# Perceiver layers: the value and output weights of the self attention joined into one matrix on chip

### What does this kernel compute?

```python
qkv = hidden_states @ c_attn_w + c_attn_b
Q, K, V = jnp.split(qkv, 3, axis=2)
attn_scores = jnp.einsum('bse,bte->bst', Q, K) * SCALE
Q_cam, K_cam, V_cam = (Q[:, :, :D_K], K[:, :, :D_K], V[:, :, :D_K])      # D_K = 128
base_A = jax.lax.stop_gradient(jax.nn.softmax(jnp.einsum('bsd,btd->bst', Q_cam, K_cam) * SCALE, axis=-1))
layer_weight = jax.nn.sigmoid(cam_w0[0] + cam_w1[0] * LAYER_DEPTH)
cam_ctx = jnp.einsum('bst,btd->bsd', base_A, V_cam)
cam_bias = jnp.einsum('bsd,btd->bst', jnp.tanh(cam_ctx * cam_gate), K_cam)
cam_bias = cam_bias * (SCALE * layer_weight)
final_attn = jax.nn.softmax(attn_scores + cam_bias, axis=-1)
context = jnp.einsum('bst,bte->bse', final_attn, V)
output = context @ c_proj_w + c_proj_b
```

### What was edited?

The value weights and the output matrix are multiplied on chip once (`join`), and the product, split in high and low f16, stands behind the 128 camera columns of the value weights: the value product now gives 128 camera columns and 256 columns that are already projected. The mix then gives the output itself, in one product, and the copy of the mix and the output product (`keep_mix`, `output`) are gone. The bias of the values is sent through the output matrix once (`join_bias`) and added to the output bias, on which GpSimd's bias additions now wait. The weighted camera part is added to the first half of the queries on VectorE, so the second scores take two products in place of three. The additions to the residual move one place ahead in the last steps.

```diff
--- before.py
+++ after.py
@@ -37,7 +37,9 @@
 ROUND = 1.5 * 2.0 ** 23
 BIG = 3.0e38
 F8_MAX = 240.0
-L0_LOADS = 10
+QKV0 = 2 * D + P
+WIDE_V = P + D
+L0_LOADS = 12
...
@@ -278,17 +280,18 @@
 
 
     m, a = g.m, g.a
-    raw = own.enter_context(nc.sbuf_tensor("raw_attn", [P, CC, 3 * D], F32))
+    raw = own.enter_context(nc.sbuf_tensor("raw_attn", [P, CC, QKV0], F32))
     loaded, stepped = g.sem("attn_loaded"), g.sem("attn_stepped")
 
     def load(eng):
         eng.dma_start(raw[:], a["l0_attn_w"]).then_inc(loaded, 16)
-        for dst, name in ((m.attn_proj, "l0_proj_w"), (m.qk_bias, "l0_qk_bias"), (m.cam_gate, "l0_gate_vec")):
+        for dst, name in ((m.attn_proj, "l0_proj_w"), (m.attn_wv_t, "l0_wv_t"), (m.v_column, "l0_v_column"),
+                          (m.qk_bias, "l0_qk_bias"), (m.cam_gate, "l0_gate_vec")):
             eng.dma_start(dst[:], a[name]).then_inc(g.l0_loaded, 16)
-        for dst, name in ((m.v_bias, "l0_v_bias"), (m.proj_bias, "l0_proj_bias"), (m.cam_w0, "l0_w0"),
+        for dst, name in ((m.v_bias[:, 0:P], "l0_v_bias"), (m.proj_bias, "l0_proj_bias"), (m.cam_w0, "l0_w0"),
                           (m.cam_w1, "l0_w1"), (m.ln_weight, "l0_ln_weight")):
             n = dst.shape[1]
-            eng.dma_start(dst[:], a[name].rearrange("(a n) -> a n", a=1).broadcast_to([P, n]))\
+            eng.dma_start(dst if n == P else dst[:], a[name].rearrange("(a n) -> a n", a=1).broadcast_to([P, n]))\
                 .then_inc(g.l0_loaded, 16)
         eng.dma_start(m.mask[:], a["pair_mask"]).then_inc(g.l0_loaded, 16)
         eng.dma_start(m.ident_h[:], a["ident_h"]).then_inc(g.l0_loaded, 16)
...
@@ -1062,15 +1064,17 @@
     normed = [g.sem(f"sa_normed{w}") for w in range(2)]
     turned, turn_kept = g.sem("sa_turned"), g.sem("sa_turn_kept")
     cam_done, cam_tanh, cam_kept = g.sem("sa_cam_done"), g.sem("sa_cam_tanh"), g.sem("sa_cam_kept")
-    mixed, mix_kept = g.sem("sa_mixed"), g.sem("sa_mix_kept")
-    out_done, added, biased = g.sem("sa_out"), g.sem("sa_added"), g.sem("sa_biased")
+    mixed, added, biased = g.sem("sa_mixed"), g.sem("sa_added"), g.sem("sa_biased")
+    joined, joined_hi, joined_lo = g.sem("sa_joined"), g.sem("sa_joined_hi"), g.sem("sa_joined_lo")
+    bias_joined, bias_ready, cleared = g.sem("sa_bias_joined"), g.sem("sa_bias_ready"), g.sem("sa_cleared")
...
-    v_bank, out_bank = g.bank[1][:, 0:D], g.bank[5][:, 0:D]
+    v_bank, out_bank = g.bank[1][:, 0:WIDE_V], g.bank[5][:, 0:D]
+    join_bank = g.bank[4][:].rearrange("p (c n) -> p c n", c=CC)
+    bias_bank = g.bank[5][:, D:2 * D]
     score_bank = [g.bank[2][:, w * P:(w + 1) * P] for w in range(2)]
     turn_bank = g.bank[3][:, 0:2 * P].rearrange("p (w n) -> p w n", w=2)
     cam_bank = g.bank[4][:, 0:P]
-    mix_bank = g.bank[7][:, 0:D].rearrange("p (c n) -> p c n", c=CC)
     DRAIN = TILES
 
     def has(t):
@@ -1081,8 +1085,9 @@
         return slice(0 if has(i - 1) else 1, 2 if has(i - 3) else 1)
 
     def gpsimd(pool):
+        nc.gpsimd.memset(m.v_bias[:, P:WIDE_V], 0.0).then_inc(cleared, 1)
         ln.rstd(pool, 3)
-        pool.wait_ge(g.l0_loaded, 16 * L0_LOADS)
+        pool.wait_ge(bias_ready, 1)
         for q in range(2):
             rows = slice(q * TH, (q + 1) * TH)
             pool.wait_ge(ln.normed, (q + 1) * TH)
@@ -1104,9 +1109,11 @@
 
     def project_v(pe, i):
         wait(pe, v_kept, i)
+        if i == 0:
+            pe.wait_ge(joined_lo, 1)
         factors = []
         for c in range(CC):
-            ws = [w[:, c, 2 * D:3 * D] for w in (m.attn_w_hi, m.attn_w_lo)]
+            ws = [w[:, c, 2 * D:QKV0 + D] for w in (m.attn_w_hi, m.attn_w_lo)]
             factors += split_factors(m.xt_hi[:, c, i, :], m.xt_lo[:, c, i, :], *ws)
         accumulate(nc, v_bank, factors).then_inc(v_done, 1)
 
@@ -1129,41 +1136,48 @@
         if has(t):
             pe.wait_ge(cam_kept, t + 1)
             mine = qk[t % RING]
-            accumulate(nc, score_bank[1], [(mine[:, 0, :], mine[:, 2, :]), (mine[:, 1, :], mine[:, 3, :]),
+            accumulate(nc, score_bank[1], [(mine[:, 1, :], mine[:, 3, :]),
                                            (cam[t % 2][:], mine[:, 2, :])]).then_inc(scored[1], 1)
 
     def context(pe, t):
         pe.wait_ge(turn_kept, t + 1)
         pe.wait_ge(v_kept, t + 1)
         wait(pe, cam_tanh, t)
+        if t == 0:
+            pe.wait_ge(joined_lo, 1)
         nc.tensor.matmul(cam_bank, v[t % RING][:, 0:P], probs_t[:, 0, :],
                          start=True, stop=True).then_inc(cam_done, 1)
 
     def mix(pe, t):
         pe.wait_ge(turn_kept, t + 3)
-        wait(pe, mix_kept, t)
-        for c in range(CC):
-            mm = nc.tensor.matmul(mix_bank[:, c, :], v[t % RING][:, c * P:(c + 1) * P], probs_t[:, 1, :],
-                                  start=True, stop=True)
-        mm.then_inc(mixed, 1)
-
-    def output(pe, t):
-        pe.wait_ge(mix_kept, t + 1)
         if t == 0:
             pe.wait_ge(prep.meant, 1)
+            pe.wait_ge(bias_ready, 1)
         wait(pe, added, t)
-        accumulate(nc, out_bank, [(ctx_t[:, c, :], m.attn_proj[:, c, :])
-                                  for c in range(CC)]).then_inc(out_done, 1)
+        nc.tensor.matmul(out_bank, probs_t[:, 1, :], v[t % RING][:, P:WIDE_V], start=True, stop=True).then_inc(mixed, 1)
+
+    def join(pe):
+        pe.wait_ge(g.l0_loaded, 16 * L0_LOADS)
+        for k in range(CC):
+            mm = accumulate(nc, join_bank[:, k, :], [(m.attn_wv_t[:, c, k * P:(k + 1) * P], m.attn_proj[:, c, :])
+                                                     for c in range(CC)])
+        mm.then_inc(joined, 1)
+
+    def join_bias(pe):
+        accumulate(nc, bias_bank, [(m.v_column[:, c, :], m.attn_proj[:, c, :])
+                                   for c in range(CC)]).then_inc(bias_joined, 1)
 
     def tensor(pe):
         project_qk(pe, 0)
-        project_v(pe, 0)
+        join(pe)
         for i in range(DRAIN):
             if i:
                 turn(pe, i)
             score(pe, i)
             if has(i + 1):
                 project_qk(pe, i + 1)
+            if i == 0:
+                project_v(pe, 0)
             if has(i - 1):
                 context(pe, i - 1)
             if has(i - 3):
@@ -1171,12 +1185,11 @@
             if has(i + 1):
                 project_v(pe, i + 1)
             if i == 0:
+                join_bias(pe)
                 prep.sum_rows(pe)
             if i == 2:
                 for k in (2, 3):
                     ln.transpose(pe, k)
-            if has(i - 3) and has(i + 1):
-                output(pe, i - 3)
 
     def softmax_exp(act, w, t, i):
         act.wait_ge(maxed[w], t + 1)
@@ -1199,15 +1212,15 @@
         wait(act, scored[1], t - 1)
         nc.scalar.activation(cam[t % 2][:], cam_bank, ACT.Tanh, scale=m.cam_gate[:]).then_inc(cam_tanh, 1)
 
-    def keep_mix(act, t):
-        act.wait_ge(mixed, t + 1)
-        wait(act, out_done, t)
-        nc.scalar.activation(ctx_t[:], mix_bank, ACT.Copy).then_inc(mix_kept, 1)
+    def joined_high(act):
+        act.wait_ge(joined, 1)
+        nc.scalar.activation(m.attn_w_hi[:, :, QKV0:QKV0 + D], join_bank, ACT.Copy).then_inc(joined_hi, 1)
 
     def scalar(act):
         act.wait_ge(weighed, 1)
         nc.scalar.activation(sig[:], layer_weight[:], ACT.Exp, scale=-1.0).then_inc(weighed, 1)
         prep.size_of(act, 2)
+        joined_high(act)
         for i in range(DRAIN):
             if i:
                 keep_turn(act, i)
...
@@ -1250,10 +1261,20 @@
 
     def weigh_cam(dve, t):
         dve.wait_ge(cam_tanh, t + 1)
-        nc.vector.tensor_scalar(cam[t % 2][:], cam[t % 2][:], layer_weight[:], None, ALU.mult).then_inc(cam_kept, 1)
+        nc.vector.scalar_tensor_tensor(cam[t % 2][:], cam[t % 2][:], layer_weight[:], qk[t % RING][:, 0, :],
+                                       ALU.mult, ALU.add).then_inc(cam_kept, 1)
+
+    def joined_low(dve):
+        dve.wait_ge(joined_hi, 1)
+        nc.vector.tensor_tensor(m.attn_w_lo[:, :, QKV0:QKV0 + D], join_bank, m.attn_w_hi[:, :, QKV0:QKV0 + D],
+                                ALU.subtract).then_inc(joined_lo, 1)
+
+    def keep_bias(dve):
+        dve.wait_ge(bias_joined, 1)
+        nc.vector.tensor_tensor(m.proj_bias[:], bias_bank, m.proj_bias[:], ALU.add).then_inc(bias_ready, 1)
 
     def add(dve, t):
-        dve.wait_ge(out_done, t + 1)
+        dve.wait_ge(mixed, t + 1)
         dve.wait_ge(biased, 2)
         nc.vector.tensor_tensor(m.x[:, t, :], m.x[:, t, :], out_bank, ALU.add).then_inc(added, 1)
 
@@ -1270,7 +1291,7 @@
         ln.variance(dve, 3)
         dve.wait_ge(weighed, 4)
         keep_qk(dve, 0)
-        keep_v(dve, 0)
+        joined_low(dve)
         for i in range(DRAIN):
             if has(i - 2):
                 dve.wait_ge(scored[1], i - 1)
@@ -1279,11 +1300,15 @@
                 softmax_max(dve, 1, i - 2)
             if i == 1:
                 prep.means(dve)
+                keep_bias(dve)
             invert(dve, 0, i)
```

(49 more changed lines are left out.)

### What did one profiled run look like?

The page is one execution under the profiler, slowest core; times in us unless marked ns, Lnnn a source line. Parts: engine busy times, 40 slices in busy tenths (PEclk is TensorE's granted clock), DMA queues, the critical chain, the costliest instruction groups (busy, mean ns, idle before and its releaser), DMA issues. The chain is left out here.

```text
span 740.7 us, 15816 instructions
## 1 busy us (share of the span) xinstructions
PE 675.4 (91%) x5517; PEld 453.4 (61%) x5517; DVE 583.6 (79%) x1142; ACT 421.8 (57%) x1324; POOL 384.9 (52%) x340
## 2 busy tenths in 40 slices
PE   8998999997576799999997999799999999999987
PEld 4674676796244454444444776477777777776754
DVE  4568889766888766676767898988888898889787
ACT  2668787555677322322357885355656566665675
POOL 1502855291355153344685553556666778767312
PEclk9999999999989699999999999999999999999999
DMA  8564000300000324410000000023422212121001
GB/s 240 146 201 180 1 2 2 97 7 0 1 2 0 90 86 114 165 37 1 25 19 1 2 2 1 22 65 101 140 85 59 64 46 66 45 65 24 1 8 51
DMA packets 33606, 41.96 MB, mean 57 GB/s; under 512 B 15104, under 2 KB 23296, under 8 KB 32640
## 3 DMA queue, kind: packets, MB, share of 16 engines
q1 hardware_dynamic: 32304, 39.95, 18.1%
q10 hardware_dynamic: 1232, 1.11, 0.5%
HBM read 40.00 MB, written 1.05 MB: 55 GB/s over the span
## 5 line engine op out<-in xcount | busy, mean ns | idle before, releaser
L2469 POOL TENSOR_TENSOR ra_direct<-ra_direct,ra_crossed 128x512 f32<-128x512 f32 x64 | 81.1, 1268 | 71.3 <-DVE ra_crossed L2655 71.0
L2655 DVE SCALAR_TENSOR_TENSOR ra_crossed<-bank,ra_bias,ra_sin 64x512 f32<-64x512 f32 x128 | 96.0, 750 | 1.9
L1871 POOL TENSOR_TENSOR r_turned<-r_times_a,r_times_b 128x1024 f32<-128x1024 f32 x24 | 56.4, 2348 | 65.6 <-DVE r_times_b L2093 65.6
L852 POOL TENSOR_TENSOR c_probs<-c_probs,c_inverse 128x512 f32<-128x512 f32 x32 | 33.2, 1039 | 58.3 <-DVE c_inverse L879 58.3
L2604 ACT ACTIVATE ra_probs_t<-bank 64x256 f32<-64x256 f32 x64 | 24.2, 378 | 63.5 <-PE bank L2543 63.1
L2612 ACT ACTIVATE ra_probs<-ra_masked,ra_neg_max 128x64 f32<-128x64 f32 x128 | 42.9, 336 | 17.8 <-DVE ra_neg_max L2675 17.5
L2179 POOL TENSOR_TENSOR ra_w_lo<-ra_raw,ra_w_hi 128x768 f16<-128x768 f32 x32 | 52.7, 1646 | 0.0
L816 ACT ACTIVATE c_probs<-bank,c_neg_max 128x128 f32<-128x128 f32 x128 | 45.6, 384 | 11.5 <-DVE c_neg_max L870 11.4
L58 PE MATMUL bank<-xt_hi,ra_w_hi 128*128 128x512 f16 x128 | 49.3, 385 | 0.9 <-PEq L1815 0.9
L58 PE MATMUL bank<-xt_hi,ra_w_lo 128*128 128x512 f16 x128 | 49.0, 383 | 0.0
L58 PE MATMUL bank<-xt_lo,ra_w_hi 128*128 128x512 f16 x128 | 49.0, 383 | 0.0
(11 more groups left out here) (313 smaller groups left out, 2204.3 us busy)
## 6 DMA issues: line engine op xcount, KB each, us to landing
ra_raw<-l_attn_w_dram SPq DMA_DIRECT2D x32, 384.0 KB, 3.0
wq<-l_wq_dram SPq DMA_DIRECT2D x16, 256.0 KB, 3.5
wo<-l_wo_dram SPq DMA_DIRECT2D x16, 256.0 KB, 3.9
wkcq<-l_wkcq_dram SPq DMA_DIRECT2D x16, 192.0 KB, 3.1
ra_wo<-l_attn_wo_dram SPq DMA_DIRECT2D x1, 2048.0 KB, 10.6
wqr<-l_wqr_dram SPq DMA_DIRECT2D x16, 96.0 KB, 3.1
x_res<-x_dram ACTq DMA_DIRECT2D x4, 256.0 KB, 4.6
wkv<-l_wkv_dram SPq DMA_DIRECT2D x16, 64.0 KB, 2.8
```

What stands on the lines that cost most here:

```text
L852: nc.gpsimd.tensor_tensor(out=probs[u][:, at, :], in0=probs[u][:, at, :], in1=inverse[u][:, at].unsqueeze(2).broadcast_to([P, HP, L]), op= ...
L1871: nc.gpsimd.tensor_tensor(out=turned[k % 3][:], in0=times_a[k % 2][:], in1=times_b[k % 2][:], op=ALU.add).then_inc(rotated, 1)
L2469: nc.gpsimd.tensor_tensor(out=direct[e][k][:], in0=direct[e][k][:], in1=crossed[k][:], op=ALU.add).then_inc(roped, 1)
L2655: ins = nc.vector.scalar_tensor_tensor(dst[out_lo:out_lo + rows].rearrange("p t (b s) -> p (t b) s", b=2), src[lo:lo + rows], bias[e][lo:l ...
```

### How long did it take before?

| what | value |
| --- | --- |
| three runs | 739.97, 743.52, 740.38 us; median 740.38 |
| the profiled execution | 742.42 us, its span 740.7 us |
| busy over the span | TensorE 675.4 us (91%), VectorE 583.6 (79%), ScalarE 421.8 (57%), GpSimd 384.9 (52%) |
| busy from 160 to 170 us | TensorE 10.00 us, VectorE 7.31, ScalarE 4.53, GpSimd 8.38 |
| busy from 170 to 180 us | TensorE 6.73 us, VectorE 6.22, ScalarE 4.68, GpSimd 0.70 |
| busy from 180 to 190 us | TensorE 6.69 us, VectorE 7.54, ScalarE 7.76, GpSimd 0.81 |

### What happened to the run time?

| | before | after |
| --- | --- | --- |
| median | 740.25 us (739.97 to 743.52, 4 runs) | 747.95 us (747.50 to 749.23, 4 runs) |
| the profiled execution, its span | 742.42, 740.7 us | 749.23, 746.7 us |

A forecast was written before the change was run, and what follows sets the result against it. It took TensorE, never resting up to 170 us, to bound the full regime, then a drain ladder of VectorE, ScalarE and TensorE. Full regime 0.0 us, drain gain 1 us, handed on by the FFN: 739.5 us, range 737.0 to 742.5.

The forecast's parts named there:

- The sum for the full stretch: Layer 0 self attention up to the turn of tile 7: savings 4.2 and 1.1 us against costs 2.6, 1.8 and 0.9: 0.0 us.
- Some waits at the start are covered by the join: Start of layer 0's self attention: the join fills some existing waits, no size given; the full regime comes out no more than even.
- The prices of the products: TensorE: 0.22 us per f32 product of 128 columns, 1.13 per output product, 0.33 for 128 more columns in six value factors.
- the bound: Self attention of layer 0 up to 170 us: TensorE never rests, 10.00 of 10 us busy between 160 and 170.
- The 1.1 us forecast for the score products: Full regime, up to the turn of tile 7: five score products of 0.22 us go from TensorE, saving 1.1 us.
- The drain's net gain of 1 us: Last tiles: TensorE's 1.9 us of kept-mix waits and four ScalarE copies go, VectorE loses some 0.5; net gain 1 us.
- the strongest way to the other side: Head of the softmax ladder: join there, GpSimd's additions some 3 us later, drain gives nothing, 2.7 us of joins stays: 743 us.

### Why the forecast of no change was wrong

The forecast was 739.5 us, within 737.0 to 742.5; measured were 747.95, and a ratio of 1.0095 (1.0070 to 1.0119). The stage is here the stretch from the first query product of the self attention to GpSimd's first weighting of the FFN's weights; it took 54.7 us before and 58.2 after, read to 0.1 us from one trace each. The main cause is the head that the joins put at its start: the products of the joins on TensorE, the copy and the subtraction that turn them into an operand, and GpSimd's bias additions, which wait for the joined bias. Added alone to the kernel before, into tiles that nothing reads, it made the kernel slower by the ratio 1.0047 (1.0031 to 1.0064) and the stage longer by 4.3 us. Taken out of the changed kernel alone, it brought it to 0.9982 (0.9957 to 1.0007) of the time before, and the stage to 0.8 us less than before.

- **The sum for the full stretch, "0.0 us, no more than even", is the step that failed.** The full stretch is the time in which TensorE never rested. The sum set 2.7 us of joins against 2.7 us given back by the loop (4.2 of output products and a wait, and 1.1 of score products, less 2.6 of wider value products). Both sides were mis-sized. The head cost 4.3 us: with TensorE's products of the joins alone the stage was 2.5 us longer than without any of the head, near the 2.7 of the forecast. The two bias additions of GpSimd, which now wait 8.3 us for the joined bias, cost 0.8; with them at their old place the stage was that much shorter. They held the normalisation of two tiles on VectorE (1.85 us, 0.73 with them early), and every maximum from tile 2 on was 1.1 us late by it. The other 1.0 is what is left for the chain: copy on ScalarE (0.60), subtraction on VectorE (0.69) ahead of the first maximum, and the first value product behind both.
- **"Some waits at the start are covered by the join" was wrong.** The first maximum of the softmax came at 144.98 us where it had been at 142.10, 1.7 us later when the 1.2 us of later start are taken off, and the first transposition of probabilities, in step 1, 3.85 us later. The join made waits there (1.65 us of VectorE for the copy, 0.83 of TensorE for the eviction of the values) and covered none that counts.
- **The loop gave back 1.1 us where 2.7 stood in the sum.** With the whole head taken out of the changed kernel the first maximum of tile 7, behind the full stretch, came at 173.55 us, with a start 0.3 us earlier, against 175.01 before. The prices of the products were right; the bound was not. I took TensorE, busy for 10.00 of 10 us from 160 to 170 us, to set every period, and so to hand on each product saved. In the changed kernel without the head it was busy for 9.76 us of the same stretch, and VectorE for 8.32, 7.31 before. Some instructions of VectorE have become longer: the eviction of the values takes 0.55 us (0.42 before), and the camera addition four times 1.05 to 2.00 us, where the scaling before it took more than 0.3 us three times, 1.27 at most. That VectorE now sets a part of the periods fits this, but no run shows it: with the scaling put back, TensorE's waits for it stayed (2.1 us in three) and the stage was 0.7 us longer, and the wider eviction wasn't tried alone. Of the five periods between the maxima from tile 2 to tile 7 of the changed kernel two became shorter by the 0.8 us of products that one tile saves, two stayed within 0.1 us, and the first became longer by 0.4. The 1.1 us forecast for the score products that go were not there in full. On the kernel before, the camera part alone moved the stage by 0.2 us, to the slower side, ratio 1.0017 (0.9995 to 1.0040); on the changed kernel it was worth 0.7 us of stage.
- **The drain's net gain of 1 us did not come.** The drain is the finishing of the last tiles behind the loop. The waits for the kept mix did go, and so did ScalarE's copies. Yet from the first maximum of tile 7 to the end of the stage it is 18.9 us in the changed kernel as before, and 19.3 in the changed kernel without the head. From the maximum of tile 7 of the first scores to its maximum of the second it is 8.54 us (179.67 to 188.21) where it was 7.63 (175.01 to 182.64), with the joins and without them alike. An addition of 0.41 us stands ahead of the normalisation, and TensorE's granted clock is 0.50, the 1.2 GHz level, from 181 to 191 us, where it was 1.00, that of 2.4 GHz: a score product of two passes takes 0.63 us and not 0.39, and the last maximum waits 0.75 us for it, not 0.31. TensorE had been busy for 7.37 of the 10 us before it fell; in the kernel before it was busy for 6.73 us from 170 to 180 us, and the clock stayed at 1.00. The changed kernel without the joins was at 0.50 in its last stretch too, and not slower than before, so the clock isn't what made the change slow. How much of the missing gain it took no run separates.
- **The mechanism of the strongest way to the other side was the right one**: the join at the head of the ladder (the chain in which every engine waits for the one before), later additions, and a drain that gives nothing back. It was sized at 2.7 us and 743 us, for it held the products alone, and it put the additions some 3 us later, where they came 9.5 us later. In the stage it is 4.3 less 0.8: 3.5 us, and it is handed on through the FFN behind, as the forecast said of gains.

What stays open: the profiled spans differ by 6.0 us (740.7 and 746.7), and the stage holds 3.5 of them. 1.2 stand ahead of the stage, among instructions that the change doesn't touch. The two loads that the change adds don't explain them: they are issued at 48.6 and 49.1 us, and VectorE was 1.2 us late at 25 us already. At the start of the stage this offset was between -1.2 and +2.5 us in the traces of the other kernels. The last 1.3 stand in the last self attention, where the waits for the load of a small bias are 4.1 us in four and none before; they also were 2.9 us with the camera part alone, and none in the changed kernel without the head. The kernel before itself spread from 738.24 to 744.58 us within one job, and its medians in three jobs were 740.25 (4 runs), 741.17 and 743.15. But the low end of the interval, 5.2 us, is above 3.5, and with the additions of GpSimd early it was 3.9 against a stage of 2.7. For the head added alone the time grew by 3.8 us, not more than its stage (4.3). So in the change as a whole 1 to 2 us that no run explains may belong to the change.

### What carries over to other kernels?

Work moved to "once, ahead of the loop" has a price of its own when it stands at the head of a dependent ladder. In this kernel it cost its products, the chain that turned them into an operand and what started behind it, and nothing later absorbed it (4.35 us at the maximum of tile 2, 4.3 at the end). Such a join could be done where its engines rest, well ahead of the stage, since its inputs are plain weights; that wasn't tried here. And before a product taken off a full engine is counted as time, look at the second engine's load in the same stretch: with VectorE busy for 7.3 of 10 us, and its own instructions made longer, only 1.1 of 2.7 us came through.

### What did the runs show of the hardware that was not expected?

A short VectorE instruction was held until GpSimd's running instruction ended. The tile views of the camera instruction, before (one operand from SBUF and a column) and after (two operands from SBUF and a column):

```profile
L1253 DVE TENSOR_SCALAR sa_cam<-sa_cam,sa_layer_weight x8: 283/287/1268, 147.4 to 180.8; 128x128 f32<-128x128 f32 x8
```

```profile
L1264 DVE SCALAR_TENSOR_TENSOR sa_cam<-sa_cam,sa_layer_weight,sa_qk x8: 340/702/2004, 153.4 to 185.9; 128x128 f32<-128x128 f32 x8
```

Undisturbed the addition takes 0.34 us, only 0.05 more than the scaling. The four of the changed kernel that start while GpSimd rounds the FFN's weights (9.55 of 10 us busy) took 1.40, 2.00, 1.05 and 1.12 us, and each ends 0.13 to 0.15 us behind the instruction of GpSimd that ran when it started. The longest, and the instruction of GpSimd that it waited out:

```profile
161.97 1.98 POOL L364 TENSOR_SCALAR l_raw_ffn<-l_raw_ffn,ffn_inverse 128x2048 f32<-128x2048 f32 x1
```

```profile
162.08 2.00 DVE L1264 SCALAR_TENSOR_TENSOR sa_cam<-sa_cam,sa_layer_weight,sa_qk 128x128 f32<-128x128 f32 x1
```

The scaling of the kernel before was held too, three times in eight (0.56, 1.12 and 1.27 us). With the addition put into the kernel before, three of eight were held (1.04, 1.38 and 1.54 us). The normalisation, a scaling with one large operand, was held too, beside GpSimd's addition at 150.63 us: 1.85 us for two, and 0.73 with that addition moved away.

The Trainium skill, "SBUF — State Buffer", section "Who interferes with whom", says that VectorE has a second pair of ports which it shares with GpSimd as an exclusive lock: an instruction with two SBUF inputs contends with a GpSimd instruction that reads SBUF, and so does a VectorE instruction in a mode that uses both ports, which tensor_scalar can enter. By that rule the trace agrees in both cases, 2.00 us beside 0.34 and 1.85 beside 0.73.
